# Reading a group's expert registers on TensorE: one read of four, or four reads with bounds checks

**Profiler page.** How to read it: one execution, slowest core, us unless ns; L and a number is a source line. 1 busy time by engine, 2 the same in 40 slices (tenths; PEclk the granted TensorE clock), 3 DMA queues, 4 the chain that set the end, 5 groups by cost and what they waited for, 6 DMA issues and landing times.

```text
span 1316.6 us, 24331 instructions
## 1 busy us (share of the span) xinstructions
PE 1130.2 (86%) x9115; PEld 651.3 (49%) x9115; DVE 934.9 (71%) x1978; ACT 760.1 (58%) x1482; POOL 510.1 (39%) x580
## 2 busy tenths in 40 slices
PE   2763999967888989898899999999999999889990
PEld 1463899953333423334334443444444446589890
DVE  7475553358988878888998889898889954353243
ACT  1020233431566857777798888898989973233340
POOL 2025543537544533423333333423322104723775
PEclk8675899975687978979999999999999985589995
DMA  4621233410000000000000000000000001223453
GB/s 157 186 65 60 88 103 109 142 30 22 20 9 10 16 9 9 9 1 2 1 2 1 2 1 1 1 1 2 1 2 1 2 1 57 70 86 85 140 140 114
DMA packets 74800, 57.94 MB, mean 44 GB/s; under 512 B 7603, under 2 KB 68150, under 8 KB 74550
## 3 DMA queue, kind: packets, MB, share of 16 engines
q1 hardware_dynamic: 66494, 39.60, 10.1%
q0 software_dynamic: 8192, 16.79, 4.4%
HBM read 27.73 MB, written 28.57 MB: 43 GB/s over the span
## 4 chain that ended last, share of the span: by engine, by line
PE 67%; DVE 19%; ACT 5%; issue 4%; POOL 3%; DMA 1%; SPq 0%; POOLq 0%; DVEq 0%; ACTq 0%
PE acc L1652 18%; PE six L1623 10%; DVE mxp L1226 9%; PE six L1454 6%; PE misc L1623 5%; PE six L1465 3%; PE acc L1479 3%; PE six L1479 3%; ACT PB L854 2%; DVE x L1132 2%; PE six L1443 2%; PE six L1425 2%; PE six L1636 2%; PE six L1410 2%; PE six L1422 1%
## 5 line engine op out<-in xcount | busy, mean ns | idle before, releaser
L1226 DVE TENSOR_REDUCE mxp<-six 128x2 f32<-128x1024 f32 x512 | 600.1, 1218 | 96.8 <-PE six L1636 94.2
L854 ACT ACTIVATE PB<-six 128x512 f32<-128x512 f32 x682 | 386.4, 598 | 115.1 <-PE six L1623 79.6
L1652 PE MATMUL acc<-PB,Vg 128*32 128x256 f32 x4096 | 352.5, 419 | 16.4 <-ACT SC L841 16.3
L1636 PE MATMUL six<-K,Q 32*128 32x512 f32 x1024 | 273.6, 538 | 44.9 <-DVE mxp L1226 37.3
L1623 PE MATMUL six<-Q,K 32*128 32x512 f32 x682 | 286.6, 526 | 0.0
L854 ACT ACTIVATE PB<-misc 128x512 f32<-128x512 f32 x342 | 204.6, 598 | 48.3 <-PE six L1623 39.2
L1623 PEld LDWEIGHTS six<-Q,K 32*128 32x128 f32 x682 | 112.7, 193 | 154.9 <-ACT PB L854 89.5
L1623 PE MATMUL misc<-Q,K 32*128 32x512 f32 x342 | 179.9, 526 | 0.0
L501 POOL DMA_INDIRECT xs<-hbs,dest x128 | 123.4, 964 | 131.6 <-DVE dest L1118 94.7
L1144 DVE TENSOR_SCALAR PB<-six 128x512 f32<-128x512 f32 x96 | 64.1, 668 | 141.9 <-PE six L1454 140.3
L1652 PEld LDWEIGHTS acc<-PB,Vg 128*32 128x32 f32 x4096 | 84.4, 111 | 150.9 <-issue 96.7
(11 more groups left out here) (275 smaller groups left out, 1435.2 us busy)
## 6 DMA issues: line engine op xcount, KB each, us to landing
yd<-PB SPq DMA_DIRECT2D x40, 256.0 KB, 2.4
xs<-turned SPq DMA_DIRECT2D x4, 1472.0 KB, 12.1
K<-xs SPq DMA_DIRECT2D x20, 256.0 KB, 4.4
Q<-xs SPq DMA_DIRECT2D x20, 256.0 KB, 4.6
x<-in_x SPq DMA_DIRECT2D x4, 512.0 KB, 6.1
SC<-in_w_om SPq DMA_DIRECT2D x1, 2048.0 KB, 12.1
xs<-hbs,dest POOLq DMA_INDIRECT x128, 2.2
out<-x SPq DMA_DIRECT2D x8, 256.0 KB, 3.2
```

The lines of the kernel that those rows point to most:

```text
L854: act.activation(PB[:, s % 3, j, :], scores, ACT.Exp).then_inc(G_("act_taken"), 1)
L1226: dve.reduce_max(dst, taken_slot("max", s, i).rearrange("p (a n) -> p a n", a=2), AX.X).then_inc(G_("max_taken"), 1)
L1636: ins = pe.matmul(slot[:, c * BLK:(c + 1) * BLK], Q[rows, G % NG, t * P:(t + 1) * P], K[rows, G % NG, th * BLK:(th + 1) * BLK], start=True ...
L1652: ins = pe.matmul(acc[RB * j:RB * (j + 1), n], Vg[:, G % 2, t, j, :], PB[:, s % 3, j, n], start=(t == 0 and half == 0), stop=(t == TPB - 1 ...
```

**Timings so far.**

- time, median of 3 runs: 1304.23 us (1303.65 to 1309.07)
- profiled execution, its own time: 1318.4 us
- its span: 1316.6 us
- TensorE matmuls busy: 1130.2 us (86%)
- VectorE / ScalarE / GpSimd busy: 934.9 / 760.1 / 510.1 us
- share of TensorE in the chain that ended last: 67%
- share of "issue" in that chain: 4%

**Computes.**

```python
logits = jnp.einsum('btd,ed->bte', x, router_w)
top_vals, top_idx = jax.lax.top_k(logits, K)          # K = 2 of E = 8 experts
top_w = jax.nn.softmax(top_vals, axis=-1)
h = jnp.square(jax.nn.relu(jnp.einsum('nd,edh->enh', xf, w1)))
y = jnp.einsum('enh,ehd->end', h, w2)                 # only the chosen two are used
out = jnp.einsum('nk,nkd->nd', w_f, y_sel)
x = x + out
```

**Patch.** One call that reads up to four integers of `tw` into registers of TensorE, with the check of their bounds left out, becomes a list of up to four calls, each of which reads one integer and checks it against its bounds. The place in the program is the same: behind the group's waits and ahead of its turns.

```diff
                 if n:
                     pe.wait_ge(G_("lines_stored"), n)
-                _, experts = nc.values_load_multi_w_load_instructions(
-                    tw[0:1, b, TG * g:min(RT, TG * (g + 1))], engines=[PE], min_val=0, max_val=HID * (E - 1),
-                    skip_runtime_bounds_check_because="VectorE bounds each of them when it writes them")
+                experts = [pe.value_load(tw[0:1, b, r:r + 1], min_val=0, max_val=HID * (E - 1))
+                           for r in range(TG * g, min(RT, TG * (g + 1)))]
                 for i, at in enumerate(experts):
                     r = TG * g + i
                     expert_at[b, r] = at
```

**Outcome.** Run time went up by 5.0%.

The kernel after took 1375.94 us in the median (1370.83 to 1387.49, 10 runs), the kernel before in the same comparison 1309.24 us (1303.65 to 1316.55). The ratio is 1.0502 (95% interval 1.0467 to 1.0538): 66.7 us slower. The profiled execution has a span of 1375.9 us, 59.3 more than that of before, which was itself a long one: 1318.4 us, 9.2 above the median of its kernel.

The account below looks back on a forecast made before the run. TensorE was taken to bound the expert layers. Reads of 1.01 us plus checks of 0.3 to 0.8, less 0.5 to 0.9 hidden, left 0.75 us a group: 1304 + 36 = 1340; predicted 1338 us, range 1310 to 1380.

Parts of the forecast that it names:

- That TensorE bounds the stage: In the expert layers TensorE sets the pace, working 54.26 of 55 us and 34.80 of 35 us in two stretches.
- what its sequencer adds in sight goes to the end whole: At a group's turns, what holds TensorE up goes to the end almost whole, as the other engines have room.
- That the reads run one after the other: Ahead of a group's turns, the reads run in sequence, as a check behind each will force.
- The price of three more reads: Ahead of a group's turns, three added reads at 338 ns each add 1.01 us per group of four.
- the price of the checks: Two to four operations or branches for each of four registers, 42 ns per register operation: 0.3 to 0.8 us a group.
- What the lead hides: TensorE's sequencer runs ahead of the array, hiding 0.5 to 0.9 us of the 1.3 to 1.8 us added per group.
- the array idle ahead of the turns in 11 places: Before the change, a read costs the array nothing except in 11 places where it idled 12.7 us in all.
- some 0.9 us between the last read: The kernel before's last read, at 1271.5 us, leaves some 0.9 us before the first of three turns.
- The other side that was named: Overlapping reads and short checks take at most 0.8 us, all hidden at the turns: 1304 us; within 0.5% had 11%.

**Why the prediction had the direction and half of the size.**

**The main cause.** The kernel became 66.7 us slower (1309.24 to 1375.94) since the burst of four reads and four checks ahead of a group's turns holds TensorE's sequencer longer than the array has work queued. The array's idle time ahead of the turns rose from 7.2 to 64.6 us, 57.4 us more. The two expert layers, which hold all these groups, took 336.9 us in place of 269.4, so the whole change lies in them. With the very same reads and checks, but only one of four left ahead of the turns and the others put one by one between the later steps, the kernel took 1318.09 us against 1306.86 before, and the idle time was 7.7 us. So it is the burst that costs, and not the instructions in it.

**That TensorE bounds the stage, and that what its sequencer adds in sight goes to the end whole: right, but something comes on top.** The layers grew by 67.5 us, by 54.6 of idle time and by 12.9 of busy time of the matmuls. The prediction had nothing for the second. An estimated half of it is overlap between neighbouring matmuls that is lost at each wait, 0.16 us a time at one place.

**That the reads run one after the other: right, and not for the reason given.** The prediction had the checks force it. With four single reads and no check they still started only when the one before had ended, in one group at 228.7, 229.0, 229.7 and 230.1 us.

**The price of three more reads: right.** The prediction had 1.01 us a group, three times the 338 ns of a read of four. With four single reads and no checks the burst ahead of the turns grew from 0.51 to 1.61 us on average, 1.10 more. One single read takes 301 ns, and the next starts 0.36 us after it; four registers in one read cost 37 ns more than one register. The page "DMA: Bandwidth & Descriptors" of the Trainium skill, in "Latency and other measured facts", gives about 600 ns as the floor of such a load and says that the compiler unrolls it four times by default to spread that cost. Here a load took 301 ns, so the measurement decides on the figure. That four registers in one instruction take nearly the time of one agrees with spreading; four single loads in a row spread nothing.

**The step that failed: the price of the checks.** The prediction took two to four register operations of some 42 ns for each register, 0.3 to 0.8 us a group. A check is one register operation of 148 ns and an assertion of 18 ns, and between the instructions stand gaps that no row shows as busy. A read with its check takes 0.65 us from start to start, a read alone 0.36, so a check costs 0.29 us, or 1.1 us for a group of four. The runs agree: with the checks left out of the kernel after, the burst fell from 2.62 to 1.61 us, by 1.0; with four checks put behind the one read of four, it grew from 0.51 to 1.61, by 1.1. On such gaps, the page "Perfetto Trace Analysis" of the Trainium skill says under "Sequencer-only Instruction (DRAIN, etc)" that the profiler reports only the execute part of an instruction. The trace agrees, as 301 + 148 + 18 = 467 ns of shown work take 0.65 us.

**What the lead hides: about right, and a little more than was said.** The prediction let it hide 0.5 to 0.9 us of what is added. The change added 2.62 - 0.51 = 2.11 us to a group on average and 57.4 / 48 = 1.20 us of idle time, so the lead hid 0.91. Put together, the forecast had 1.0 for the reads and some 0.55 for the checks less 0.8 hidden, 0.75 a group and 36 us in all. The runs have 1.1 and 1.0 less 0.9, 1.2 a group and 57 us. Nearly all of these 21 us is the price of the checks. The other 12 between the 34 us forecast and the 66.7 measured lie near the 12.9 by which the matmuls of the layers were busy for longer.

**Two readings of the trace of before that were wrong, without harm to the sum.** The prediction had the array idle ahead of the turns in 11 places for 12.7 us. Of these only 3 places with 3.6 us are idle time of the array (6 with 7.2 us, all causes taken together); the other 8, with 9.2 us, are pauses of the weight loads. And it put some 0.9 us between the last read, at 1271.5 us, and the turns, which takes that read to have the median length. It took 1.231 us:

```profile
L1437 PEldq TENSOR_LOAD <-tw x1: 1231/1231/1231, 1271.5 to 1271.5; - x1
...
1272.77 0.52 PE L1443 MATMUL six<-cst,Q 128*128 128x128 f32 x3
```

It ends at 1272.72, and the first turn starts right behind it. So nothing was left there: the kernel before already ran close to the edge in places.

**Which half of the change did it: neither alone.** Single reads without checks took 25 us more than the kernel before (1331.9 against 1306.86), checks behind one read of four 16.5 us (1323.32). In the expert layers both cost the same, 19.3 us (288.6 and 288.7 in place of 269.4), with 22.9 and 22.7 us of idle time ahead of the turns. Both halves at once cost 67.5 us there and not 38.5, as each alone hides for the greater part in the same lead. The prediction did subtract the lead only once, which is why its mechanism stands.

**The other side that was named,** four reads that overlap, with short checks, in no more than 0.8 us and so behind the lead: it did not come. The reads do not overlap, and four of them with their checks take 2.62 us on average.

**What stays open.** The second read of the burst took over 500 ns and not 300 in 23 of the 48 groups of the kernel after, and in 32 of them without the checks. Five reads of the kernel before took over 1.2 us, up to 1482 ns. A slow second read lengthens its burst by 0.2 to 0.3 us, in the run without checks at times by more; what these reads wait for was not tried. Of the 11.1 us that the layers took more than before when the reads were spread between the steps, 8.9 are longer busy time of the matmuls at the same granted clock; what lengthens them was not separated.

**What to carry to other kernels.**

In this kernel the sequencer's instructions were free up to the work that TensorE had queued, and cost their full time beyond. So ask of each place how long the whole burst is against the queued work, not how much is added in all: in this kernel 184 checked reads cost 67 us in bursts of four and 11 us one by one. Where registers are needed in numbers, read them in one instruction, and put reads and checks between steps of array work, ahead of need. Price a checked read by a measured pair of start times, not by the busy rows, which leave out more than a quarter of it (467 of 650 ns are shown).

**What the runs showed of the hardware.**

A read of four registers took 338 ns, of one 301 ns. Two reads in a row did not overlap: their starts lay 0.36 us apart, and 0.65 us with a check between them.

In the run with every read and check made twice, the idle stretches of TensorE cost more than themselves. In the kernel after, with waits of about 1.4 us a group, the granted clock over the two expert layers was 0.93 and 0.94, against 0.94 and 0.95 before the change, and the first products took 406 ns each against 395. With waits of 3.6 us a group (171.4 us in 48 waits) it was 0.81 and 0.82, and those products took 486 ns. After a stand of 4.1 us the clock of the next 3.4 us was granted at 0.53, and all matmuls together were busy for 57 us more than in the kernel after. That second price was not in the expectation of 120 us, and this run took 165 more than the kernel after.
